# A graph attention layer as one streamed pass: logits, running maxima, weighting and sums over gathered rows

**Profile.** One profiled execution on the slowest core, in us unless ns is written; L12 is line 12 of the kernel. 1 busy time (PEld: TensorE's weight loads), 2 busy tenths in 40 slices (PEclk: granted clock), 3 DMA queues, 4 the chain that ended last, 5 costly groups with the idle time before them and its releaser, 6 DMA issues. The chain is left out here.

```text
span 6066.0 us, 86088 instructions
## 1 busy us (share of the span) xinstructions
PE 4589.0 (76%) x23427; PEld 3587.9 (59%) x23428; DVE 3108.4 (51%) x8140; ACT 1578.2 (26%) x4023; POOL 3267.1 (54%) x2940
## 2 busy tenths in 40 slices
PE   3888486899875555879995969837466788788878
PEld 3777365677644334557775956525455677677745
DVE  5655577423344435743234139868824455455564
ACT  1000185333200005801001424437332122122221
POOL 1777687677757775700003037767313777577710
PEclk8555598999987777989996985569787899899988
DMA  4999565000169994645864646669453788688810
GB/s 116 331 339 321 168 226 171 9 1 1 20 204 337 335 329 155 217 144 184 264 196 157 211 139 203 213 246 327 140 182 108 246 262 267 192 263 261 256 41 27
DMA packets 726482, 1183.82 MB, mean 195 GB/s; under 512 B 100953, under 2 KB 503754, under 8 KB 726054
## 3 DMA queue, kind: packets, MB, share of 16 engines
q1 hardware_dynamic: 341830, 554.07, 29.3%
q0 software_dynamic: 135904, 356.79, 19.4%
q10 hardware_dynamic: 248448, 269.39, 12.4%
HBM read 818.35 MB, written 361.10 MB: 194 GB/s over the span
## 5 line engine op out<-in xcount | busy, mean ns | idle before, releaser
L2454 POOL DMA_INDIRECT max_rows<-tab,src_r x784 | 743.6, 948 | 315.4 <-issue 230.0
L403 POOL DMA_INDIRECT counts<-put_n,put_at x400 | 563.1, 1408 | 202.7 <-issue 134.9
L2496 PE MATMUL ps_t<-ident,max_rows 128*128 128x128 f32 x3136 | 430.3, 295 | 148.1 <-DMA max_rows<-tab,src_r 147.7
L2551 DVE TENSOR_TENSOR_SCAN run<-same,run,ps_t 128x256 f32<-128x256 bf16 x392 | 271.4, 734 | 471.5 <-PE ps_t L2496 471.5
L2496 PEld LDWEIGHTS ps_t<-ident,max_rows 128*128 128x128 f32 x3136 | 400.4, 207 | 173.5 <-DMA max_rows<-tab,src_r 173.1
L1939 POOL DMA_INDIRECT slot_rows<-xn,into x100 | 102.2, 1022 | 739.4 <-DVE into L1931 710.2
L1011 POOL DMA_INDIRECT late_rows<-tab,src_a x416 | 420.1, 1010 | 145.4 <-issue 117.8
L707 POOL DMA_INDIRECT logit_rows<-tab_kv,src_a x416 | 399.0, 959 | 175.7 <-issue 118.8
L707 POOL DMA_INDIRECT logit_rows<-tab,src_a x416 | 423.0, 1017 | 126.7 <-issue 114.2
L826 PE MATMUL ps_a<-msg,sel 128*128 128x264 f32 (+1 forms) x1664 | 413.6, 397 | 89.1 <-DVEq L758 46.4
L988 PE MATMUL ps_b<-q,sel_t 128*128 x832 | 301.8, 530 | 222.6 <-DVE sel_t L906 222.5
(11 more groups left out here) (482 smaller groups left out, 9979.5 us busy)
## 6 DMA issues: line engine op xcount, KB each, us to landing
blocks<-counts SPq DMA_DIRECT2D x390, 320.0 KB
slot_rows<-logit_rows ACTq DMA_DIRECT2D x208, 512.0 KB
edge_rows<-slot_rows SPq DMA_DIRECT2D x208, 512.0 KB
seg_rows<-back ACTq DMA_DIRECT2D x196, 512.0 KB, 5.2
slot_rows<-late_rows SPq DMA_DIRECT2D x104, 512.0 KB
sum_rows<-slot_rows SPq DMA_DIRECT2D x104, 512.0 KB
counts<-zeros ACTq DMA_DIRECT2D x130, 320.0 KB
wf<-in_L_ffn_W SPq DMA_DIRECT2D x57, 512.0 KB
```

What stands on the lines that cost most here:

```text
L403: nc.gpsimd.indirect_dma_start(out=g.counts, out_offset=bass.IndirectOffsetOnAxis(ap=g.put_at[:, j:j + 1], axis=0), in_=g.put_n[:, j:j + 1 ...
L2454: nc.gpsimd.indirect_dma_start(out=rows[:, b * Q + j, :], out_offset=None, in_=table, in_offset=bass.IndirectOffsetOnAxis(ap=g.src_r[:, n ...
L2496: ins = t.matmul(ps_t[:, n % R, h, at:at + P], rows[:, b * Q + 2 * h + j, c * P:(c + 1) * P], g.ident[:], start=False, stop=c == KD - 1 an ...
L2551: v.tensor_tensor_scan(run[:, b, c, 0:HG], same[:, b, 0:HG], ps_t[:, n % R, 0, c * HG:(c + 1) * HG], run[:, (b - 1) % Q, c, GP - 1:GP], AL ...
```

**Starting point.**

| What | Value |
|---|---|
| Runs | 6052.48, 6060.62, 6062.67 us |
| Profiled execution, its own time | 6067.83 us |
| Its span in the profile | 6066.0 us |
| TensorE, VectorE, ScalarE, GpSimd busy | 76%, 51%, 26%, 54% |
| TensorE's granted clock, mean | 0.82 of full |

**Reference program.**

```python
q, k, v = x @ Wq + bq, x @ Wk + bk, x @ Wv + bv
logits = sum(q[dst] * k[src], axis=-1) / sqrt(d)
e = exp(logits - segment_max(logits, dst)[dst])
attn = e / segment_sum(e, dst)[dst]
h = relu(segment_sum(attn[:, None] * v[src], dst) + x @ Ws + bs)
deg = maximum(segment_sum(ones, dst), 1)
for i in range(3):
    z = (segment_sum(h[src], dst) / deg) @ Wl[i] + bl[i] + h @ Wr[i]
    ...
```

**Modification.** In `gnn1`, stages 2, 3 and 4 become one function, `attend`. It works on chunks of 16 steps (CS), four groups each, and the last part lags the first by seven groups (LAG).

- GpSimd gathers as before, into the same ring of 16. It waits for `read` (VectorE has scored the group) and `copied` (ScalarE has copied the values).
- ScalarE copies the value halves of a group into `vals`, a ring of nine groups with a column of ones beside, and takes two exponentials per chunk.
- VectorE, in each turn: `select` for the group after next; `weigh`, four operations that make the 0/1 matrix times the exponential for the group seven back; the tile numbers read; then four times `score` and `add`. `add` is acc = acc x shrink + new sum, one operation with a factor per partition. `shrink` is 1 except for the first destination of a step, where it is the exponential of the fall from the new maximum to the carried one. There is one accumulator; `odd` is gone.
- Once per chunk, spread over three turns: TensorE turns the logits to [16, 128]; VectorE scans them (`peak`); TensorE turns the ends into one row; VectorE scans the row of 16 (`carry`); TensorE turns it back; VectorE scans again forward with the carry and then backward (`settle`), computes the drop; TensorE turns the maxima back and spreads the drop; VectorE subtracts (`lower_to`); ScalarE takes the exponentials; VectorE makes `shrink` (`rescale`).
- TensorE, in each turn: four scores for the next group and four sums for the group seven back, alternately, each one matmul with 256 or 257 columns.

`slot_rows` is not written or read in this layer. The own part `h` is stored to a DRAM table `tab_own` by `node_rows` and loaded back in the `bulk` stage after. The degree comes from the first layer, whose weights get a ninth column of ones: the logits there are a view with a stride of nine numbers.

```diff
+def attend(nc, g, table, q, acc, scale):
+    CS, LAG = W, 7
+    V, NG, NCH = LAG + 2, STEPS // Q, STEPS // CS
...
+            def _(pool):
+                for n in range(NG):
+                    b = n % Q
+                    if n >= Q:
+                        pool.wait_ge(read, n - Q + 1)
+                        pool.wait_ge(copied, n - Q + 1)
+                    for j in range(Q):
+                        nc.gpsimd.indirect_dma_start(
...
+                def copy(n):
+                    act.wait_ge(got[b], 64 * (n // Q) + 64)
...
+                    a.activation(vals[:, n % V, :, 0:D], rows[:, b * Q:(b + 1) * Q, D:2 * D], ACT.Copy).then_inc(copied, 1)
+                def exponents(c):
+                    act.wait_ge(lowered, c + 1)
+                    a.activation(ex[:, 0, at], lower[:, c % 2, :], ACT.Exp)
+                    a.activation(ex[:, 1, at], ps_c[:, 192:192 + CS], ACT.Exp).then_inc(raised, 1)
...
+                def weigh(m):
+                    dve.wait_ge(raised, m // Q + 1)
+                    if m >= 2:
+                        dve.wait_ge(summed, (m - 1) * Q)
+                    for j in range(Q):
+                        s = m * Q + j
+                        ins = v.tensor_scalar(sel[:, m % 2, j, :], g.lane[:], g.loc_a[:, s:s + 1], ex[:, 0, s:s + 1],
+                                              ALU.is_equal, ALU.mult)
+                    ins.then_inc(weighed, 1)
+                def add(k, tile):
+                    dve.wait_ge(shrunk, 2 * (k // CS) + 2)
+                    dve.wait_ge(added, k)
+                    dve.wait_ge(summed, k + 1)
+                    to = acc[:, ds(tile, 1), 0:C].rearrange("p a c -> p (a c)")
+                    v.scalar_tensor_tensor(to, to, shrink[:, k:k + 1], ps_s[:, k % 3, 0:C], ALU.mult, ALU.add).then_inc(added, 1)
+                def settle(c):
+                    o = Order(dve, own, 4 * c)
+                    dve.wait_ge(turned, 4 * c + 3)
+                    o.link(v.tensor_copy(start[:, c % 2:c % 2 + 1], ps_c[0:CS, 160:161]))
+                    o.link(v.tensor_tensor_scan(top, cut[:, c, :], ps_c[0:CS, 0:P], start[:, c % 2:c % 2 + 1], ALU.add, ALU.max))
+                    o.link(v.tensor_tensor_scan(top[:, P - 2::-1], cut[:, c, P - 1:0:-1], top[:, P - 2::-1], top[:, P - 1:P],
+                                                ALU.add, ALU.max))
...
+                for i in range(NG + LAG + 1):
+                    if i < NG:
+                        dve.wait_ge(made, i + 1)
+                        if i + 2 < NG:
+                            select(i + 2)
+                    m = i - LAG
+                    if 0 <= m < NG:
+                        weigh(m)
+                        tiles = [tiles[1], loaded(nc, mybir.EngineType.DVE, g.tile_row, m * Q, Q, NT - 1)]
...
+                    for j in range(Q):
+                        if i < NG:
+                            score(i, j)
+                        k = m * Q + j - 2
+                        if 0 <= k < STEPS:
+                            add(k, (tiles[1] if j >= 2 else tiles[0])[(j - 2) % Q])
+                        if r == 0 and j == 2:
+                            peak(c)
+                        elif r == 1 and j == 0:
+                            carry(c)
+                        elif r == 1 and j == 3:
+                            settle(c)
+                        elif r == 2 and j == 1:
+                            lower_to(c)
+                        elif r == 2 and j == 3:
+                            rescale(c)
...
+                for i in range(NG + LAG):
+                    m = i - LAG
+                    if i + 1 < NG:
+                        tiles = tiles_of(i + 1)
...
+                    for j in range(Q):
+                        if i + 1 < NG:
+                            score(i + 1, j, tiles[j])
+                        if 0 <= m < NG:
+                            total(m, j)
...
-            edge_logits(nc, g, g.tab_kv, 2 * D, q, logits, D, 0, dot_scale=D ** -0.5)
-            segment_max(nc, g, logits, maxima, 1)
-            bulk(nc, [("v", lambda v: v.memset(extra[:], 1.0)),
-                      ("v", lambda v: v.tensor_sub(logits[:], logits[:], maxima[:])),
-                      ("a", lambda a: a.activation(extra[:, :, 0:1], logits[:], ACT.Exp))])
-        edge_sum(nc, g, None, acc, extra, heads=1)
+            attend(nc, g, g.tab_kv, q, acc, D ** -0.5)
```

More of the change, by code:

```diff
@@ L1778, in gnn0 @@
         sb = ph.sb
-        logits = sb("logits", [P, STEPS, 8], F32)
+        weights = sb("weights", [P, STEPS, 9], F32)
+        logits = weights[:, :, 0:8]
         wee = sb("wee", [EA, 8], F32)
@@ L1798, in gnn0 @@
             segment_max(nc, g, logits, maxima, 8, puts=(0, PUT0))
-            bulk(nc, [("v", lambda v: v.tensor_sub(logits[:], logits[:], maxima[:])),
-                      ("a", lambda a: a.activation(logits[:], logits[:], ACT.Exp))])
-        edge_sum(nc, g, None, tail.acc, logits, heads=8)
+            bulk(nc, [("v", lambda v: v.memset(weights[:, :, 8:9], 1.0)),
+                      ("v", lambda v: v.tensor_sub(logits, logits, maxima[:])),
+                      ("a", lambda a: a.activation(logits, logits, ACT.Exp))])
+        edge_sum(nc, g, None, tail.acc, weights, heads=8)
 def softmax8(w, top, tot):
@@ L1838, in ffn0 @@
                       ("v", lambda v, b=b, be=be: v.tensor_add(b, b, be))]
-        bulk(nc, steps, loads=[(vec[q][:], (g.ins["L0_ffn_vec1"], g.ins["L0_ffn_vec2"])[q]) for q in range(2)])
+        bulk(nc, steps + [("v", lambda v: v.tensor_copy(g.deg[:], tail.acc[:, :, D + 8]))], loads=[(vec[q][:], (g.ins["L0_ffn_vec1"], g.ins["L0_ffn_vec2"])[q]) for q in range(2)])
         experts(nc, g, xt, [(g.ins["L0_ffn_W1"], ACT.Relu, vec[0][:, 1, :, :], vec[0][:, 0, :, :]),
@@ L2299, in gnn1 @@
         sb = ph.sb
[L2300 to L2302 removed]
+        acc = sb("acc", [P, NT, D + 1], F32)
         with Phase(nc) as p2:
[L2304 to L2305 removed]
             q = p2.sb("q", [P, NT, D], F32)
             with Phase(nc) as p3:
[L2308 removed]
+                k, own = p3.sb("k", [P, NT, D], F32), p3.sb("own", [P, NT, D], F32)
                 v_ = acc[:, :, 0:D]
                 node_rows(nc, g, [g.x], [(g.ins["L1_gnn_Wq"], 0, 0), (g.ins["L1_gnn_Wk"], 0, D), (g.ins["L1_gnn_Wv"], 0, 2 * D), (g.ins["L1_gnn_Ws"], 0, 3 * D)],
[L2311 removed]
+                          4 * D, g.ins["L1_gnn_b"], [(0, D, q, None), (D, 2 * D, k, g.tab_kv[:, 0:D]), (2 * D, 3 * D, v_, g.tab_kv[:, D:2 * D]), (3 * D, 4 * D, own, g.tab_own)],
                           ln=True, puts=(PUT2, EC))
[L2313 to L2318 removed]
+            attend(nc, g, g.tab_kv, q, acc, D ** -0.5)
+        h = sb("h", [P, NT, D], F32)
         wlr = sb("wlr", [P, 3, KD, 2 * D], F32)
@@ L2324, in gnn1 @@
         gam, bet = sb("gam", [P, 3, D], F32), sb("bet", [P, 3, D], F32)
-        feat, den, deg = acc[:, :, 0:D], acc[:, :, D], acc[:, :, D + 1]
+        feat, den = acc[:, :, 0:D], acc[:, :, D]
         across = lambda a: a.unsqueeze(2).broadcast_to([P, NT, D])
@@ L2329, in gnn1 @@
                   ("v", lambda v: v.reciprocal(den, den)),
[L2330 removed]
+                  ("v", lambda v: v.tensor_scalar(rdeg[:], g.deg[:], 1.0, None, ALU.max)),
                   ("v", lambda v: v.reciprocal(rdeg[:], rdeg[:])),
@@ L2970, in build @@
         g.tab_kv = dram("tab_kv", [NP_, 2 * D])
+        g.tab_own = dram("tab_own", [NP_, D])
         g.tab8 = dram("tab8", [NP_, D + 8])
@@ L2997, in build @@
         g.zeros = sb("zeros", [P, CN // CH])
+        g.deg = sb("deg", [P, NT])
         g.filled = nc.alloc_semaphore("filled")
```

182 lines of the change are left out of this document (181 added, 1 removed).

**Effect.** Change in run time: -3.9%.

| What | Before | After |
|---|---|---|
| Runs, median (range) | 6061.65 us (6052.48 to 6062.70) | 5825.12 us (5815.48 to 5829.09) |
| Profiled execution, its span | 6067.83, 6066.0 us | 5815.48, 5813.7 us |
| First gather to last addition | 829.6 us | 582.9 us |
| Last addition to averaging layers | 48.2 us | 55.4 us |

The ratio is 0.9611, 95% interval 0.9594 to 0.9627: 236.5 us less by the medians, where 209 were forecast (5825 us measured, 5851 forecast). First the stretches of the changed kernel, with the columns of the earlier trace rows: the start, the streamed pass, its tail, and the bulk stage.

A forecast was written before the change was run, and what follows sets the result against it. A line of stages, each with its own bound; in the logit pass gathers, with full DMA engines beside. The second attention falls from 829.6 to 605 us, 224.7 gained, 15.5 given back, net 209: 5851 us, range 5795 to 5930.

The forecast's parts named there:

- The mechanism: Second attention: VectorE's work level with the gathers, a loop through TensorE close to it; 5.5 us per group; chance 0.50.
- the tail: End of the streamed pass: seven turns of weighing and linked additions, two more additions, the last chunk's chain; 27 us.
- VectorE's sum: Streamed pass: select, scores, weighings, additions and chain of maxima take VectorE 5.07 us per group, level with the gathers.
- Tile-number reads: Streamed pass: reading four tile numbers costs VectorE up to 0.2 us per group.
- Handoffs: Streamed pass: VectorE and TensorE waiting for each other adds 0.25 us per group, bounds 0 and 0.8.
- The turns: Streamed pass after the first seven turns: 97 turns at 5.5 us, 533.5 us, ending at 2318 us.
- Given back: Outside the attention: load of h 12 us, third store about 2, first layer 1.5; 15.5 us in all.
- the third store: End of the projections: an added store per five tiles delays the close by about 2 us, bounds 0 and 4.
- Traffic: Streamed pass: without slot-row writes and reads the DMA engines are no bound; 215 GB/s, share about 0.65.
- The first, gathers as the bound: Streamed pass: gathers stay the bound at 5.05 us per group, stage 561 us, total 5808 us; chance 0.20.
- The second, gathers held up by VectorE's two-scalar operations: Streamed pass: weighings hold up GpSimd or VectorE, 6.1 us per group, stage 663 us, total 5910 us; chance 0.25.
- The third, a clock that stays down: Streamed pass: TensorE stays at 1.2 GHz, 7.8 us per group, stage 836 us, total 6082 us; chance 0.05.

The follow-up runs named there:

- the run with the stores: Each group's values written to the slot rows again, never read, against the changed kernel: 5831.42 us, ratio 0.9653.
- two more edits: Changed kernel with TensorE making the next turn's scores before this turn's sums and ScalarE making the select: 5798.15 us, ratio 0.9568.
- The run with all three edits: Changed kernel with TensorE's scores first, the select made by ScalarE, and the bulk stage waiting for h only where it is added: 5774.85 us, ratio 0.9534.

**Why the prediction was right, and where its terms were off.**

**The mechanism** was the forecast's: VectorE's own sum of work level with the gathers, and a loop through TensorE level with both. VectorE was 94% busy (over 90 said), the clock 0.97 (over 0.9), the gathers 975 ns. The range held the result. The measured median is 26 us below the forecast. By places the pass was 25 us shorter than said, what is given back 7 us less, the start and the tail 3 us more, 29 us in all.

**VectorE's sum** of 5.07 us per group came out nearly exactly: 20.41 us per chunk less 0.23 of waiting for queries is 20.18, or 5.05 per group (0.22 of it a wait inside the chain). Its parts: select 0.40 (0.44), weighing 0.255 (0.26, chosen between 0.20 and 0.325), score with addition 0.735 (0.34 + 0.40), chain 2.57 per chunk (2.5).

**Tile-number reads** were the term that failed: 0.2 us per group, 19 us in all. The run with fixed tiles shows none of it. The 0.55 against 0.34 us between two additions of the earlier trace rows was thus not what such a read costs here.

**Handoffs** at 0.25 us per group were about the right size for another reason. At full clock they are 0.06 (3.0 us over 51 turns from 1840 to 2100 us); the five chunks with stretches at 1.2 GHz add 12.6 us, 0.13 per group. That the sum came near 0.25 is luck. I had taken a clock of 0.95 as an even slowing. It is a few chunks of 22 to 24 us among those of 20.4.

**The turns** therefore took 5.24 us instead of 5.5: 97 of them from 1786.4 to 2294.5 us, 25 us less than forecast. From the first gather to the first of them 45.0 us passed (44.4), and the tail behind them was 29.8 us (27): its linked additions stand 0.68 us apart, not the 0.52 of the earlier trace rows, and a plain turn of the tail takes about 3.5 us.

**Given back:** 15.5 us forecast, 8.8 measured. The load of h cost 7.8 at its wait and 7.2 in the stretch, not 12, the third store 1.6, the first layer nothing that shows. A wait of about 25 us was said, 20.7 came. I had priced the 3.28 MB of h by the rate of the wait before, 2.76 MB in 12.94 us or 213 GB/s; together the loads are 6.04 MB in 20.71 us, 292 GB/s. That fits a part of such a wait that doesn't depend on the size and that I counted twice; these two waits are all that speaks for it.

**Traffic:** a DMA share of 0.65 was said, 0.76 came. It mattered little: the run with the stores, at 0.96, leaves at most some 25 us for it.

**The rivals.** The first, gathers as the bound at 5.05, is what the kernel becomes with two more edits (stage 555.6, 561 said). The changed kernel itself stood between: GpSimd waited 7.9 us for VectorE's scores, none of it in the 260 us from 1840 to 2100. The second, gathers held up by VectorE's two-scalar operations, had the kind right and the culprit mostly wrong: with all 416 weighings still there and only the select moved to ScalarE, the gathers' mean fell from 974 to 949 ns. In the changed kernel 53 of 416 gathers are over 1.0 us and lose 11.6 us in all: 3.3 the one at the start, 5.8 the 27 beside a select, 2.3 the 21 beside the backward scan of the chain, 0.3 four beside weighings alone. As GpSimd was ahead of VectorE there, that cost nothing; with the scores first it cost the 0.3 us per chunk that the pace lay above 20.05. The Trainium skill, SBUF — State Buffer, section "SBUF: two separate sides", has the shared port pair locked for the whole instruction. The trace agrees for the select, as the last section shows: a gather lost 0.12 to 0.32 us because that was what was left of the select. What kept the cost small is how seldom the two met, and that the weighings mostly passed. The third, a clock that stays down, occurred in patches only.

**What to carry to other kernels.**

Before adding engines' work per turn, trace the loop of waits that runs through two of them: the same TensorE instructions with the next turn's inputs first were worth 12 us here, since the loop no longer ran through VectorE's weighing and stretches at a lower clock were absorbed. When three paces lie within 5% of each other, relieving one uncovers the next, so look for the two or three small edits that go together; and let a stage wait for each load where it is used, not at its head.

**What the runs showed of the hardware that I had not expected.**

**Gathers ride at another engine's pace without a wait.** From 1840 to 2100 us of the changed kernel 204 gathers follow at 20.41 us per 16, though undisturbed ones take 20.05, and none waits for another engine. The distance to the scores stays at 14.32 us. The difference is 26 longer gathers, of which GpSimd's timeline shows one of each kind:

```profile
2005.12 0.94 POOL L1051 DMA_INDIRECT pair_rows<-tab_kv,src_a  x1 [0.30 <-issue]
2006.36 1.27 POOL L1051 DMA_INDIRECT pair_rows<-tab_kv,src_a  x1 [0.30 <-issue]
...
2011.69 1.06 POOL L1051 DMA_INDIRECT pair_rows<-tab_kv,src_a  x1 [0.30 <-issue]
```

VectorE's timeline beside them:

```profile
2006.34 0.47 DVE L1096 TENSOR_SCALAR sel_t<-locs,pidx 128x512 f32<-128x512 bf16 x1
...
2011.51 0.47 DVE L1143 TENSOR_TENSOR_SCAN tops<-cut,tops 16x127 f32<-16x127 bf16 x1
```

The first began just behind a select, the second 0.17 us behind a backward scan. A gather that would run ahead meets such an operation, is lengthened and falls back, so the two stay in step: read from timelines and not tested by an edit of its own, though the run with the select on ScalarE, where 14 gathers are over 1.0 us and lose 1.2 us in all, agrees.

**A gather loses what is left of the select.** In the changed kernel 25 gathers started 0.02 to 0.24 us after a select. One lost nothing; each of the other 24 lost, to 0.01 us, what was left of the select 0.13 us into the gather (the 0.13 is fitted to these rows). The one above: the select ends at 2006.81, 0.32 us after 2006.49, and the gather took 1.27 us instead of 0.95. Two gathers that started less than 0.07 us before a select lost nothing. Beside a backward scan a select isn't needed: over all traces six gathers that started 0.12 to 0.20 us behind one, with no select near, took 1.03 to 1.11 us, while those placed so behind the other scans took 0.94 to 0.95. Which operation of the chain holds them is not shown.

**A gather can be held far longer.** The one of 4.24 us stood beside a 3.55 us minimum over 16 x 3328 bf16 numbers and two selects after it:

```profile
1748.06 3.55 DVE L1168 TENSOR_REDUCE whole<-cut 16x26 f32<-16x3328 bf16 x1
1751.54 0.86 DVE L1096 TENSOR_SCALAR sel_t<-locs,pidx 128x512 f32<-128x512 bf16 x2
```

The 5.41 us clearing of `acc` (1742.72) delayed none (0.94 to 0.96 us), nor did the same minimum in 26 pieces over 5.04 us. But the minimum isn't what holds it. In the run with the select on ScalarE the same minimum, with no select behind it, delayed none either:

```profile
1746.85 3.55 DVE L1181 TENSOR_REDUCE whole<-cut 16x26 f32<-16x3328 bf16 x1
```

```profile
1747.69 0.95 POOL L1054 DMA_INDIRECT pair_rows<-tab_kv,src_a  x1 [0.30 <-issue]
1748.94 0.94 POOL L1054 DMA_INDIRECT pair_rows<-tab_kv,src_a  x1 [0.30 <-issue]
```

The run with all three edits repeats that, while all nine other traces in which the selects stand behind the whole minimum have such a gather, of 4.2 to 4.8 us. By the count above the long gather lost what lay between 1749.10 and the selects' end at 1752.40, 3.30 us; it took 4.24 - 0.95 = 3.29 longer. So it was held until the selects were over, from 2.4 us before the first of them began. That selects waiting in VectorE's queue behind a long operation hold a gather already is what this suggests; no edit tests it alone. With the pieces the select waits only behind a short one.
